# Three gate-weight tiles kept as float16 in DRAM for the start of the second gate stage of a recurrent-plus-FFN layer

## The chip, the cores and the metric

The kernel runs on the 8 cores of one Trainium2 chip. Each core takes one of the eight sequences and runs the same program on its own data; the cores exchange nothing. The metric is the device time of the slowest core in microseconds (us). A change of 2% is what counts as faster or slower.

## The reference

For each sequence (L = 2048 tokens, 2048 features) the layer computes, from the layer-normed input `xn`:

```python
xn = _layernorm(x)
s  = deltanet(xn, Wq, Wk, Wv, Wg, bg, Wo, bo)     # linear recurrent attention, 16 heads of 128
gate = silu(qlinear(xn, wq_gate, s_gate))         # qlinear: (int weight - 128) * scale, 5632 outputs
up   = qlinear(xn, wq_up, s_up)
g  = silu(qlinear(gate * up, wq_down, s_down))    # 5632 -> 2048
out = x + s * g
```

The three FFN weight matrices arrive as int32 numbers from 0 to 255. Those numbers are exact in float16.

## The kernel before, in words

The program is written by hand, engine by engine: each engine's function is a list of instructions with explicit semaphore waits, and its order is the order in the source. Nothing is scheduled at build time. The stages, in order of time:

1. **Projections and recurrence** (to about 866 us). 64 units `w`, each a group of four heads and a block of 128 tokens. TensorE multiplies the normed input by the q, k and v weights (L566) and runs the recurrence; VectorE rotates q and k with tables `rope`, which SyncE loads (L474) two units ahead; GpSimd (POOL) adds the rotated halves (L392, L394) and scales the state (L388). Between its adds, GpSimd also issues the transfers of this stage. In the units of the list `CAST` (10 to 26 and 36 to 48, every second one) it issues a DRAM to DRAM transfer `wdc <- wd`, which turns one tile of down weights from int32 to float16 (L398). In unit 44 SyncE spills the second half of the normed input, float16, to `xn_sp`.
2. **Output projection** (L687), stored to `s_sp`.
3. **Gate stage, twice** (`tp` = 0, 1), each for half of the tokens. The gate and up weights are 44 tiles `m` of 128x4096 (`wgu`, int32, 2 MB each). Function `ffn_weights(m)` on GpSimd loads tile m into one of three buffers `raw` (L426); the transfer casts int32 to float16 on its way. VectorE subtracts 128 (`zero_point`, L1101) and forms sums for a Strassen-like scheme of seven products `p1` to `p7` (L740), each of 8 matmuls of 128x512.
4. **Down stage, twice**, after each gate stage (L825), with weights from `wdc` (L438), then the finishing steps: VectorE multiplies by `s` and adds `x` (L1199, L1202), with tiles that SyncE loads (`ein_s`, `ein_x`, and `ein_l` for the last two of the first half, outputs 30 and 31), and SyncE stores the result (L546).

The change acts at the border between the first down stage and the second gate stage. What happens there:

- SyncE brings the second half of the normed input back, `xr <- xn_sp`, 4 MB in four transfers (L538). The first two signal `xa_in`, the last two `xb_in`. Behind them in the same queue are the four `ein_l` loads.
- GpSimd issues the loads of the tiles m = 44, 45 and 46: `raw(44)` once the down product 6 is through, `raw(45)` once product 3 is through, `raw(46)` once VectorE has done the multiplication for output 30 (it waits `mul_ve`).
- VectorE waits for `xa_in`, forms the first sum of the input (`x_sum`, L1097), subtracts the zero point of tile 44 (L1101) and forms its first weight sum. Then TensorE may start `p1(44)`. `p2(44)` waits `xb_in` as well. `p6(44)` waits until ScalarE has copied the result of `p1` (`keep`, L1434), and ScalarE stands before that in line behind the silu that needs VectorE's last steps of the down stage, one of them after output 30. `p7(44)` needs the weight sum `sum3(44)` (L1126), which VectorE does after output 31 and a third sum of the input.

GpSimd's transfers run in the software queue (q0), SyncE's in the hardware queue (q1); both are served by the same 16 DMA engines.

Of the kernel before, what the change touches and what calls it, by code (L numbers as in the profile page):

```python
# [9 lines left out]
F16 = mybir.dt.float16  # L10
# [25 lines left out]
NB = FKT  # L36
# [23 lines left out]
def build_program():  # L60
    nc = bass.Bass("TRN2", target_bir_lowering=False)

    def ext(name, shape, dt, kind="ExternalInput"):
        return nc.dram_tensor(name, shape, dt, kind=kind).ap()
# [8 lines left out]
    wgu_h = ext("wgu", [NB, 128, 4096], I32)  # L73
# [6 lines left out]
    yt_sp = ext("yt_sp", [NG - 1, 4, 128, HG * 512], BF16, "Internal")  # L80
    s_sp = ext("s_sp", [DT, 128, L], F32, "Internal")
    xn_sp = ext("xn_sp", [128, KT * LH], F16, "Internal")
    wdc = ext("wdc", [NP, 2, 128, 4 * KQ * 128], F16, "Internal")

    def at(name, parts, cols, dt, offset):
# [78 lines left out]
    def n_state(u):  # L164
        return cnt(u, (NC - 1,))
# [25 lines left out]
    with contextlib.ExitStack() as st:  # L191
        def sem(name):
            return st.enter_context(nc.semaphore(name))

        def sems(name, n):
            return [sem(f"{name}{i}") for i in range(n)]
# [24 lines left out]
        raw_in, zero_ve, prep_ve = sems("raw_in", 3), sem("zero_ve"), sem("prep_ve")  # L221
# [7 lines left out]
        wd_in, wz_act = [sems(f"wd_in{i}h", 2) for i in range(2)], sem("wz_act")  # L229
        t_ve, dsum_ve = sem("t_ve"), sem("dsum_ve")  # L230
        plain_mm = sem("plain_mm")
        wdc_out = sem("wdc_out")
        d_mm = {p: sem(f"d{p}_mm") for p in range(1, 8)}
        keep_act, out_ve = sem("keep_act"), sem("out_ve")
        silu_act, mul_ve, add_ve = sem("silu_act"), sem("mul_ve"), sem("add_ve")
# [26 lines left out]
        def raw(m):  # L262

            return (raw0[m // NB], raw1, raw2)[m % NB % 3]
# [75 lines left out]
        def sliced(tp, s):  # L340

            return tp * 14 + s - 1
# [18 lines left out]
        with nc.Block() as blk:  # L361
            @blk.gpsimd
            def _(e):
                def weights(slot, p, g):
                    for hf in range(2):
                        c0 = hf * 8 * 512
                        e.dma_start(wsl[slot][:, c0:c0 + 4096], w_h[p][g, :, c0:c0 + 4096]
                                    ).then_inc(w_in[slot][hf], 16)

                kw = dict(base=0, allow_small_or_imprecise_dtypes=True)  # L370
                e.dma_start(wgb[:], wg_h).then_inc(wg_in, 16)
                weights(0, "k", 0)
                e.iota(t1k[:, 0:128], pattern=[[1, 128]], channel_multiplier=-1, **kw).then_inc(iota_done, 1)
                weights(1, "q", 0)
                weights(2, "v", 0)
                weights(3, "k", 1)
                weights(4, "q", 1)
                for w in range(NU + 2):
                    if w == 3:
                        e.wait_ge(xn_act, 4)  # L380
                        weights(5, "v", 1)
                    u = w - 2
                    if u >= 0 and SEQ[u][1] not in (0, NC - 1):
                        g, c = SEQ[u]
                        s3 = S_f[g % 2][:].rearrange("p (h j) -> p h j", j=129)
                        a0 = c * H + g * HG
                        e.wait_ge(s_add, n_state(u))
                        e.tensor_tensor(s3, s3, aC[:, a0:a0 + HG][:, :, None].broadcast_to([128, HG, 129]),  # L388
                                        ALU.mult).then_inc(s_mul, 1)
                    if w < NU:  # L390
                        e.wait_ge(k_rot, w + 1)
                        e.tensor_tensor(t1k[:], t1k[:], t2k[:], ALU.add).then_inc(k_add, 1)  # L392
                        e.wait_ge(q_rot, w + 1)
                        e.tensor_tensor(t1q[:], t1q[:], t2q[:], ALU.add).then_inc(q_add, 1)  # L394

                    if w in CAST:
                        i = CAST.index(w)
                        e.dma_start(wdc[i // 2, i % 2, :, :], wd_h[i // 2, i % 2, :, :]).then_inc(wdc_out, 16)  # L398
                    if w in (27, 31):
                        o = 0 if w == 27 else 3  # L400
                        e.wait_ge(k_mm, w + 1)
                        weights(o, "k", 2 + o // 3)
                        e.wait_ge(q_mm, w + 1)
                        weights(o + 1, "q", 2 + o // 3)
                        e.wait_ge(v_mm, w + 1)
                        weights(o + 2, "v", 2 + o // 3)
                    if w == 50:
                        e.wait_ge(xt_mm, 2 * NC)
                        e.dma_start(wob[0][:], wo_h[0, :, :]).then_inc(wo_in[0], 16)
                    if w == NU:  # L410
                        e.wait_ge(k_mm, NU)
                        for dt in range(1, 4):
                            e.dma_start(wob[dt][:], wo_h[dt, :, :]).then_inc(wo_in[dt], 16)
                        e.wait_ge(v_mm, NU)
                        e.wait_ge(xn_out, 16)
                        for m in range(2):
                            e.dma_start(raw(m)[:], wgu_h[m, :, :]).then_inc(raw_in[m], 16)
                for dt in range(4, DT):
                    e.wait_ge(wo_mm, 4 * (dt - 3))
                    e.dma_start(wob[dt % 4][:], wo_h[dt, :, :]).then_inc(wo_in[dt % 4], 16)  # L420

                def ffn_weights(m):
                    if m % NB >= 3:
                        e.wait_ge(p4_mm, m - 2)
                        e.wait_ge(prep_ve, 4 * (m - 2))
                    e.dma_start(raw(m)[:], wgu_h[m % NB, :, :]).then_inc(raw_in[m % NB % 3], 16)  # L426

                def down_weights(tp, s):
                    if tp == 0 and s == 0:
                        e.wait_ge(wdc_out, 16 * 2 * NP)  # L430
                    for a in range(2):
                        if s in (2, 3):
                            e.wait_ge(plain_mm, tp * 8 + 4 * (s - 2) + 2 * a + 2)
                        elif s >= 4:
                            e.wait_ge(d_mm[(2, 4)[a]], sliced(tp, s - 2))
                            e.wait_ge(dsum_ve, 4 * sliced(tp, s - 2))
                        c = a * 2 * KQ * 128
                        e.dma_start(wdr[s % 2][:, c:c + 2 * KQ * 128], wdc[s // 2, s % 2, :, c:c + 2 * KQ * 128]  # L438
                                    ).then_inc(wd_in[s % 2][a], 16)

                for tp in range(2):
                    if tp == 0:
                        ffn_weights(2)
                    else:
                        e.wait_ge(d_mm[6], 14)
                        ffn_weights(NB)
                        e.wait_ge(d_mm[3], 14)
                        ffn_weights(NB + 1)
                        e.wait_ge(mul_ve, 2 * DT - 2)
                        ffn_weights(NB + 2)  # L450
                    for i in range(3, NB):
                        ffn_weights(tp * NB + i)
                        if i == 34:
                            down_weights(tp, 0)
                    e.wait_ge(p3_mm, (tp + 1) * NB)
                    down_weights(tp, 1)
                    for s in range(2, 2 * NP):
                        down_weights(tp, s)

            @blk.sync  # L460
            def _(e):
# [14 lines left out]
                def ein_load(n):  # L476
                    dt, c0 = out_at(n)
                    ts, tx, (s_in, _), (x_arrived, _) = ein_of(n)
                    e.dma_start(ts[:], s_sp[dt, :, c0:c0 + 512]).then_inc(s_in, 16)
                    e.dma_start(tx[:], xT_h[dt * 128:(dt + 1) * 128, c0:c0 + 512]).then_inc(x_arrived, 16)  # L480
# [1127 lines left out]
```

## Time and profile before

| quantity | value |
|---|---|
| median of 3 runs | 2741.73 us (2740.58 to 3087.99) |
| profiled execution, its own time | 2740.35 us |
| its span on the slowest core (core 6) | 2738.5 us |
| spans of the 8 cores | 2725.5 to 2738.5 us |
| TensorE busy | 2659.3 us, 97% |
| VectorE, ScalarE, GpSimd busy | 1505.0, 884.4, 332.3 us |
| software queue q0 | 195.11 MB, 38.9% of the 16 DMA engines' span |
| hardware queue q1 | 109.13 MB, 14.5% |

The time is that of the slowest core's span plus some 1.9 us around it. Busy shares say which engine has work nearly always; a wait of TensorE is a direct loss only where TensorE has no slack later on. Megabytes of a queue are counted at the destination, so a tile of `wgu` counts as 1.05 MB although 2.1 MB are read. The DMA rows of a stretch give, for each queue, how much of the 16 engines' time its packets took in that stretch.

### The profile page before, as it was taken

To read this page: it belongs to the slowest core of one execution; us is meant where nothing else is said; L and a number is where in the kernel's file an instruction comes from. 1 tells how busy PE (TensorE), PEld (TensorE's weight loads), DVE (VectorE), ACT (ScalarE), POOL (GpSimd) and SP (SyncE) were. 2 spreads that over 40 slices of the span, in tenths; PEclk is the share of its full clock that TensorE was granted. 3 is DMA by queue.
4 is the path that set the end of the run, shared out by engine and by line. 5 is a ranking of instruction groups with operands and counts; after the bars stand their busy time and mean duration, and the time that the engine had idled before them with its cause. 6 is when DMAs were issued, how large, how long until landed. Compare 5 with 4: busy or idle time off the path is not lost.

```text
span 2738.5 us, 41280 instructions; the slowest of 8 cores (2725.5 to 2738.5 us)
## 1 busy us (share of the span) xinstructions
PE 2659.3 (97%) x14092; PEld 1267.2 (46%) x14092; DVE 1505.0 (55%) x2588; ACT 884.4 (32%) x1191; POOL 332.3 (12%) x398
## 2 busy tenths in 40 slices
PE   5999999999999999999999999998999999999997
PEld 2555555555554444444444444443444444444443
DVE  3767776666665000556555565544665555565554
ACT  3444443333333212222222233332322222233332
POOL 1222223333222000000000000000000000000000
PEclk9999999999999999999999999999999999999999
DMA  9535657756312543455555536777544445435764
GB/s 192 115 65 90 117 100 128 118 79 134 80 61 46 134 114 114 81 88 84 91 88 105 91 79 154 184 200 178 104 82 92 89 82 113 89 80 142 185 187 129
DMA packets 75386, 306.89 MB, mean 112 GB/s; under 512 B 8880, under 2 KB 17200, under 8 KB 55216
## 3 DMA queue, kind: packets, MB, share of 16 engines
q0 software_dynamic: 29072, 195.11, 38.9%
q1 hardware_dynamic: 46112, 109.13, 14.5%
q8 instruction: 120, 1.97, 0.3%
q14 instruction: 82, 0.67, 0.1%
HBM read 409.14 MB, written 67.11 MB: 174 GB/s over the span
## 4 chain that ended last, share of the span: by engine, by line
PE 88%; DMA 4%; DVE 4%; issue 2%; ACT 2%; SPq 0%; DVEq 0%; POOL 0%; ACTq 0%; POOLq 0%
PE pb L740 38%; PE pb L566 19%; PE pb L825 18%; PE pb L687 8%; DMA wsl<-wv 2%; DMA ein_l<-xT 1%; DVE bnst L928 1%; PE pb L629 1%; PE pb L600 1%; PE pb L577 1%; PE pb L609 0%; DVE kb L983 0%; PE pb L619 0%; ACT qkT L1363 0%; PE pb L656 0%
## 5 line engine op out<-in xcount | busy, mean ns | idle before, releaser
L566 PE MATMUL pb<-wsl,xnT 128*128 128x512 bf16 x3072 | 699.8, 381 | 12.8 <-DMA wsl<-wq 5.2
L566 PEld LDWEIGHTS pb<-wsl,xnT 128*128 128x128 f16 x3072 | 292.0, 98 | 336.3 <-issue 20.7
L740 PE MATMUL pb<-xt,raw 128*128 128x512 f16 x1408 | 333.3, 380 | 1.7 <-ACT gset L1446 1.7
L1140 DVE TENSOR_TENSOR glow<-pb,glow 128x512 f32<-128x512 f32 x88 | 60.9, 692 | 369.7 <-PE pb L740 369.7
L1140 DVE TENSOR_TENSOR gset<-pb,gset 128x512 f32<-128x512 f32 x176 | 121.4, 690 | 206.5 <-PE pb L740 148.7
L740 PEld LDWEIGHTS pb<-xt,raw 128*128 128x128 f16 x1408 | 137.6, 98 | 169.6 <-issue 4.6
L825 PE MATMUL pb<-gu,wdr 128*128 128x512 bf16 x968 | 213.2, 379 | 0.0
L740 PE MATMUL pb<-xr,raw 128*128 128x512 f16 x704 | 170.9, 387 | 10.1 <-DVE raw L1101 7.2
L1468 ACT ACTIVATE wdr<-wdr,nzero 128x2816 f16<-128x2816 f16 x64 | 166.2, 2632 | 43.1 <-DMA wdr<-wdc 43.1
L687 PE MATMUL pb<-yto,wob 128*128 128x512 bf16 x768 | 177.5, 381 | 0.0
L426 POOL DMA_DIRECT2D raw<-wgu x86 | 46.3, 538 | 1060.4 <-DVE wsum L1134 518.0
L740 PE MATMUL pb<-xt,wsum 128*128 128x512 f16 x704 | 168.0, 382 | 3.4 <-ACT glow L1434 3.4
L740 PE MATMUL pb<-xr,wsum 128*128 128x512 f16 x704 | 166.4, 379 | 0.9 <-DVE wsum L1126 0.7
L740 PE MATMUL pb<-xnT,wsum 128*128 128x512 f16 x704 | 166.3, 379 | 0.3 <-ACT gset L1440 0.3
L740 PE MATMUL pb<-xnT,raw 128*128 128x512 f16 x704 | 166.1, 379 | 0.0
L825 PEld LDWEIGHTS pb<-gu,wdr 128*128 128x128 f16 x968 | 94.5, 98 | 114.5
L825 PE MATMUL pb<-tsum,wdr 128*128 128x512 bf16 x616 | 137.5, 379 | 0.0
L825 PE MATMUL pb<-gu,dsum 128*128 128x512 bf16 x616 | 137.2, 379 | 0.0
L1446 ACT ACTIVATE gset<-pb 128x512 f32<-128x512 f32 x88 | 52.5, 597 | 251.9 <-PE pb L740 251.9
L971 DVE TENSOR_TENSOR t1q<-pb,rope 128x512 f32<-128x512 f32 x64 | 44.2, 691 | 156.3 <-PE pb L566 156.3
L1190 DVE TENSOR_TENSOR eg<-pb,eg 128x512 f32<-128x512 f32 x102 | 67.6, 687 | 101.0 <-PE pb L825 89.2
L687 PEld LDWEIGHTS pb<-yto,wob 128*128 128x128 bf16 x768 | 75.1, 98 | 91.5 <-issue 2.2
(138 smaller groups left out, 3422.6 us busy)
## 6 DMA issues: line engine op xcount, KB each, us to landing
raw<-wgu POOLq DMA_DIRECT2D x88, 1024.0 KB, 9.8
wdr<-wdc POOLq DMA_DIRECT2D x64, 704.0 KB, 6.7
wdc<-wd POOLq DMA_DIRECT2D x16, 1408.0 KB, 15.9
xb<-x SPq DMA_DIRECT2D x16, 1024.0 KB, 6.1
s_sp<-sst SPq DMA_DIRECT2D x16, 1024.0 KB, 8.3
yT<-eg SPq DMA_DIRECT2D x64, 256.0 KB, 4.3
ein_s<-s_sp SPq DMA_DIRECT2D x62, 256.0 KB, 6.8
ein_x<-xT SPq DMA_DIRECT2D x62, 256.0 KB, 8.2
```

Source lines behind the costliest of these rows:

```text
L426: e.dma_start(raw(m)[:], wgu_h[m % NB, :, :]).then_inc(raw_in[m % NB % 3], 16)
L566: mm = e.matmul(pb[i][:], xcols(k, c), wsl[slot][:, k * 512:(k + 1) * 512], start=(k == 0), stop=(k == KT - 1))
L577: mm = e.matmul(pb[4][0:H, 0:128], wgb[:, k * H:(k + 1) * H], xcols(k, t), start=(k == 0), stop=(k == KT - 1))
L600: mm = e.transpose(pbx[6 - hf][:, (k % 8) * 128:(k % 8 + 1) * 128], xnb[:, k * 128:(k + 1) * 128], identx[:])
L687: mm = e.matmul(wo_bank(dt, tb)[:], wob[dt % 4][:, k * 128:(k + 1) * 128], yT_cols(k, tb), start=(k == 0), stop=(k == KT - 1))
L740: mm = e.matmul(bank[:], wt[:, a + k * 128:a + (k + 1) * 128], x[:, b + k * step:b + k * step + 512], start=(first and k == 0), stop=(k == ...
L825: mm = e.matmul(bank[:], wt[:, a + k * 128:a + (k + 1) * 128], x[:, b + k * step:b + k * step + 512], start=(first and k == 0), stop=(last ...
L971: e.tensor_tensor(halves(t1), p4, cs[:, None, None, :].broadcast_to([128, HG, 2, 64]), ALU.mult)
L1140: e.tensor_tensor(etiles(m)[t][:], bank[:], etiles(m)[t][:], ALU.add).then_inc(signal, 1)
L1190: e.tensor_tensor(eg[t][:], down_bank(tp, down_slot(d, p))[:], eg[kept][:], ALU.add).then_inc(out_ve, 1)
L1446: e.activation(etiles(m)[2][:], bank_a(m)[:], AF.Copy).then_inc(u3_act, 1)
L1468: e.activation(w, w, AF.Identity, bias=nzero[:]).then_inc(wz_act, 1)
```

## The change

A new DRAM tensor `wguc` holds three tiles of gate and up weights as float16. In the units 37, 39 and 41 of the projection stage GpSimd issues one DRAM to DRAM transfer each, `wguc <- wgu`, which casts the tiles 0, 1 and 2. In the second gate stage the tiles 44, 45 and 46 (the same weights as 0, 1 and 2) are loaded from `wguc` instead of `wgu`; the load of tile 44 first waits until the three transfers have landed. The first gate stage is unchanged.

```diff
+    wguc = ext("wguc", [3, 128, 4096], F16, "Internal")
...
-        wdc_out = sem("wdc_out")
+        wdc_out, wguc_out = sem("wdc_out"), sem("wguc_out")
...
+                    if w in (37, 39, 41):
+                        i = (w - 37) // 2
+                        e.dma_start(wguc[i, :, :], wgu_h[i, :, :]).then_inc(wguc_out, 16)
...
-                    e.dma_start(raw(m)[:], wgu_h[m % NB, :, :]).then_inc(raw_in[m % NB % 3], 16)
+                    if m == NB:
+                        e.wait_ge(wguc_out, 16 * 3)
+                    src = wguc if NB <= m < NB + 3 else wgu_h
+                    e.dma_start(raw(m)[:], src[m % NB, :, :]).then_inc(raw_in[m % NB % 3], 16)
```

On GpSimd, in the projection stage, the units 36 and 37 of the kernel before (the number behind a tile's name is its buffer):

```order
L398 DMA wdc<-wd 64x11264
L388 TENSOR_TENSOR S_f_71<-S_f_71,aC 128x516 [waits s_add]
L392 TENSOR_TENSOR t1k<-t1k,t2k 128x512 [waits k_rot]
L394 TENSOR_TENSOR t1q<-t1q,t2q 128x512 [waits q_rot]
L388 TENSOR_TENSOR S_f_71<-S_f_71,aC 128x516 [waits s_add]
```

And the same place now:

```order
L399 DMA wdc<-wd 64x11264
L389 TENSOR_TENSOR S_f_71<-S_f_71,aC 128x516 [waits s_add]
L393 TENSOR_TENSOR t1k<-t1k,t2k 128x512 [waits k_rot]
L395 TENSOR_TENSOR t1q<-t1q,t2q 128x512 [waits q_rot]
L402 DMA wguc<-wgu 32x16384
L389 TENSOR_TENSOR S_f_71<-S_f_71,aC 128x516 [waits s_add]
```

The new transfer stands between GpSimd's last add of a unit and its scaling of the state, as `wdc` does in the even units. It goes in 32 rows of 16384 elements; `wdc` goes in 64 rows of 11264. Nothing else moves on any engine: the other four have the same instructions in the same order.

## Rows read from the trace of the kernel before

**Rows 1.** Page, part 1: busy us (share of the span) xinstructions.
```profile
PE 2659.3 (97%) x14092; PEld 1267.2 (46%) x14092; DVE 1505.0 (55%) x2588; ACT 884.4 (32%) x1191; POOL 332.3 (12%) x398
```

**Rows 2.** Chain of waits, 1855 to 1950 us: start us, us, what.
```profile
1884.46 38.06 DMA ein_l<-xT
```

**Rows 3.** Timeline, core 6, at the border: start, us, engine, line, operation [idle before <-releaser].
```profile
1877.07 4.67 SPq L538 DMA_DIRECT2D xr<-xn_sp  x4
1877.45 0.53 POOL L426 DMA_DIRECT2D raw<-wgu  x1 [20.80 <-PE pb L825]
...
1886.94 0.53 POOL L426 DMA_DIRECT2D raw<-wgu  x1 [8.97 <-PE pb L825]
...
1899.25 2.29 DVE L1097 TENSOR_TENSOR xt<-xr 128x4096 f16<-128x4096 f16 x1 [12.06 <-DMA xr<-xn_sp]
...
1903.04 3.57 PE L740 MATMUL pb<-xr,raw 128*128 128x512 f16 x8 [7.15 <-DVE raw L1101]
...
1909.60 3.57 PE L740 MATMUL pb<-xr,raw 128*128 128x512 f16 x8 [2.99 <-DMA xr<-xn_sp]
...
1913.06 0.53 POOL L426 DMA_DIRECT2D raw<-wgu  x1 [25.59 <-DVE eg L1199]
...
1916.23 0.69 DVE L1202 TENSOR_TENSOR eg<-eg,ein_l 128x512 f32<-128x512 f32 x1 [2.31 <-DMA ein_l<-xT]
...
1919.18 3.57 PE L740 MATMUL pb<-xt,wsum 128*128 128x512 f16 x8 [3.36 <-ACT glow L1434]
...
1922.68 0.69 DVE L1202 TENSOR_TENSOR eg<-eg,ein_l 128x512 f32<-128x512 f32 x1 [2.86 <-DMA ein_l<-xT]
...
1926.43 1.89 PE L740 MATMUL pb<-xr,wsum 128*128 128x512 f16 x8 [0.66 <-DVE wsum L1126]
```

**Rows 4.** Longest wait of TensorE, 1926.5 us to the end: total, times, longest.
```profile
PE pb L740 <- ACT gset L1446: 0.8, 1, 0.8
```

**Rows 5.** DMA queues, 1877 to 1887 us: packets, MB, share of 16 engines.
```profile
q0 software_dynamic: 21, 0.17, 10.3%
```

**Rows 6.** DMA queues, 1887 to 1897 us.
```profile
q0 software_dynamic: 160, 1.18, 66.0%
q1 hardware_dynamic: 155, 1.11, 33.9%
```

**Rows 7.** DMA queues, 1897 to 1907 us.
```profile
q0 software_dynamic: 107, 0.75, 41.9%
```

**Rows 8.** DMA queues, 1917 to 1927 us.
```profile
q0 software_dynamic: 131, 0.98, 50.1%
```

**Rows 9.** Software queue, 2000 to 2100 us (second gate stage: casting loads alone).
```profile
q0 software_dynamic: 1152, 8.39, 44.6%
```

**Rows 10.** Software queue, 1700 to 1800 us (down stage: float16 loads `wdr<-wdc` alone).
```profile
q0 software_dynamic: 1728, 8.65, 29.4%
```

**Rows 11.** Windows, core 6: us, busy of each engine, PEclk, DMA share, GB/s.
```profile
1905.00:1910.00 5.00, 2.01 (x6) 0.45 (x5) 1.94 (x4) 1.12 (x2) 0.00 (x0) 0.50 0.93 260
```

**Rows 12.** Timeline of core 0: its `p1(44)`.
```profile
1899.16 1.89 PE L740 MATMUL pb<-xr,raw 128*128 128x512 f16 x8 [3.03 <-DVE raw L1101]
```

**Rows 13.** Timeline of core 4: its `p7(44)`.
```profile
1917.98 1.89 PE L740 MATMUL pb<-xr,wsum 128*128 128x512 f16 x8 [1.41 <-DVE wsum L1126]
```

**Rows 14.** Windows, core 6, the units 36 to 43 of the projection stage.
```profile
538.00:635.00 97.00, 97.00 (x645) 51.17 (x643) 62.77 (x145) 34.66 (x57) 31.28 (x30) 1.00 0.62 115
```

**Rows 15.** Timeline, core 6, units 37 and 38.
```profile
555.05 1.05 POOL L388 TENSOR_TENSOR S_f<-S_f,aC 128x516 f32<-128x516 f32 x1 [4.42 <-DVE S_f L1048]
...
561.33 12.37 SPq L474 DMA_DIRECT2D rope<-rope  x2
...
567.82 0.69 DVE L971 TENSOR_TENSOR t1k<-pb,rope 128x512 f32<-128x512 f32 x1 [0.52 <-PE pb L566]
```

**Rows 16.** Line L398, 500 to 700 us: `wdc<-wd`, issue to landing.
```profile
DMA to landing us min/median/max: 15.1/15.5/17.6
```

**Rows 17.** Line L474, 624 to 648 us: `rope`, the slowest beside `wdc`.
```profile
DMA to landing us min/median/max: 8.0/8.5/9.0
```

## The prediction

> **What bounds the kernel now.** I read the page first: TensorE is busy 97% of the span [rows 1], so only a stretch where it stands still, or runs slow, can give time back. I then read its waits. Behind the start-up they are few, and the largest group lies at the border between the first down stage and the second gate stage. The timeline of the slowest core, 6, shows them [rows 3]: 7.15 us before `p1(44)`, 2.99 us before `p2(44)`, 3.36 us before `p6(44)`, 0.66 us before `p7(44)`. Behind them no wait of TensorE is longer than 0.8 us until the end [rows 4], so what `p7(44)` gains, the end gains.
>
> What ends these waits is the DMA. `p1(44)` starts 3.79 us after VectorE gets the first half of the input (1899.25, after 12.06 us idle, released by `xr<-xn_sp`), and those 3.79 us are the input sum and the zero point. `p2(44)` is released by the second half itself (1909.60). `p6(44)` hangs on ScalarE, which waits for VectorE, which waits for `ein_l` (1916.23); `p7(44)` hangs on `sum3`, which VectorE does after the last `ein_l` (1922.68). The chain of waits says the same in one row: 38.06 us of `ein_l<-xT` from issue to landing [rows 2]. These are all transfers of one hardware queue, in one order: `xr`, then `ein_l`.
>
> That queue is slow because it shares the 16 engines. From 1887 to 1897 us the software queue took 66.0% of them and the hardware queue 33.9%: full. Both moved almost the same number of packets, 160 and 155 [rows 6]. So packets alternate, and a cast packet costs twice as much engine time. The software queue's packets are the tiles 44 and 45, cast from int32.
>
> The Trainium skill, DMA: Bandwidth & Descriptors, section on queues, rings and completion order, says that each DMA engine goes round between queues packet by packet. By that rule, the trace agrees: 160 against 155.
>
> **The change, part by part.**
>
> *The price of a tile.* Cast loads alone: 44.6% of 100 us for 8.39 MB, 5.32 us of all engines per MB, 5.57 us per tile of 1.05 MB [rows 9]. In the crowd: 6.60 us for 1.18 MB, 5.59 us per MB [rows 6]. No row shows a plain float16 load of this tile. The nearest are `wdr<-wdc`, float16 from DRAM on the same queue, 29.4 us for 8.65 MB, 3.40 us per MB [rows 10], and `xr`, float16 on the other queue with rows of the same 8 KB, 3.39 us for 1.11 MB, 3.05 us per MB [rows 6]. Against casts that saves 36% (3.40 against 5.32) to 45% (3.05 against 5.59). I take 40%, between the two since one has the queue and the other the row size.
>
> The skill's HBM Reference, overview table, gives a core about 358 GB/s when both cores of a pair stream. If that limit on the bytes read set both prices, an estimate from it is a saving of 50%, since half of the bytes are read; the 14.6 us below would then give 7.3 us instead of 5.8.
>
> *The first half of xr, core 6.* Before it lands at 1899.2 the software queue holds the engines 10.3% of 10 us [rows 5], 6.60 us [rows 6] and 41.9% of 2.2 us [rows 7]: 1.03 + 6.60 + 0.92 = 8.55 us. 40% of that is 3.4 us. `p1(44)` starts at 1899.6 and its wait falls from 7.15 to about 3.7 us. TensorE's last down product ends at 1895.9 (1903.04 less 7.15), so the gain is real.
>
> *The second half.* Before 1909.6 both tiles are wholly through: 0.17 + 1.18 + 0.75 = 2.10 MB in 1.03 + 6.60 + 4.19 = 11.8 us [rows 5 to 7]. 40% is 4.7 us: `p2(44)` at 1904.9. The `ein_l` for output 30 follows in the same queue, so `p6(44)` moves by the same 4.7 us.
>
> *The third tile.* It is issued at 1913.06, behind `mul_ve`, and crowds only the last `ein_l` (1922.68). From 1917 to 1922.5 the software queue takes 50.1% [rows 8], 2.8 us; 40% is 1.1 us. It too is needed only later: its zero point has no wait now.
>
> *Sum.* `p7(44)` moves by 4.7 + 1.1 = 5.8 us, with 36% and 45% of 14.6 us as ends: 5.3 to 6.6 us.
>
> *The clock.* The granted clock is 0.50 from 1905 to 1910 us [rows 11], 1.2 of 2.4 GHz, after the 7.15 us standstill, and a product takes 3.57 instead of 1.89 us. On core 0, after a wait of 3.03 us, `p1(44)` ran in 1.89 us [rows 12]. So with 3.7 us core 6 may keep its clock there. I count nothing: `p2`, `p6` and `p7` each wait for something else, so a faster product makes a longer wait. At most `p6` and the `p1(45)` behind it would save 3.4 us (two times 1.68), if VectorE were early enough; from below, nothing lets a shorter standstill cost more.
>
> *Added in the projections.* Three issues of some 0.53 us, as those of tiles [rows 3], on GpSimd, between its last add and its scaling of the state. Before that scaling it idles 4.42 us in the odd unit 37 [rows 15], so nothing queued behind (the scaling, the next adds, and VectorE and ScalarE behind these) moves; without that gap it would be 3 x 0.53 = 1.6 us. The transfers: `wdc` takes 15.5 us for 1.44 MB [rows 16], so at its rate 11.3 us for 1.05 MB. A pair of units is 24.1 us long and now carries 26.8 us of transfers, so the software queue falls some 3 us behind in each of three pairs and recovers in unit 43, when nothing is added. Behind it on that queue stand only later `wdc`, read 800 us on. TensorE is busy 97.00 of 97.00 us there [rows 14], covered by the lead of `rope`, the only loads that this stage needs: issued at 561.33, read one unit (12.04 us, the spacing of the two in that row) after 567.82, a lead of 18.5 us [rows 15], against landings of at most 9.0 us beside `wdc` [rows 17]. Cost: nothing.
>
> *The wait on `wguc_out`.* One semaphore test on GpSimd 1200 us after the landing; `raw(44)` and `raw(45)` are behind it, and not late. Nothing.
>
> So 5.8 us less. Profiled execution 2740.35 - 5.8 = 2734.5 us. It lies 1.4 us under the median of the runs, 2741.73, so the median should be 2735.9 us. The other cores have the same waits in other shares, and the change is the same on each.
>
> **Rivals.**
>
> *No gain: the transfer is hidden anyway.* The wait is for `xr`, not for the tile. If the hardware queue had a pace of its own, faster neighbours would only finish earlier. For it: the waits name `xr`. Against: the engines are full and the packets alternate [rows 6]. It gives 2741.7 us, 1 either way.
>
> *More gain.* Core 4 comes out of the same border 8.45 us earlier (`p7(44)` at 1917.98 against 1926.43) [rows 13, 3], with its first half landed before TensorE needed it. If the shorter standstill keeps the clock and the chain falls into that order, core 6 gets its 8.45 and the third tile's 1.1 us, and with the 3.4 us of the clock at most 13 us: 2728.7 to 2732.2.
>
> *Slower: the tables come late.* The 32 rows of `wguc` are two per engine, at 11.3 us some 5.6 us each, against 3.9 us for each of `wdc`'s four (15.5 / 4). Now transfers also follow each other without a gap. If a `rope` load had to wait for a whole `wguc` and a whole `wdc`, 26.8 us, VectorE would stand 8.3 us beyond the lead and TensorE with it; once gives 2750, in all three pairs 2767 us. It decides from a landing of 18.5 us on. Against: eight rows per engine alternating with `wdc`'s would already land after 31 us, and the slowest took 9.0 [rows 17]; at 5.6 us instead of 3.9 that becomes 13.
>
> The skill's rule of turns by packet, quoted above, is what speaks for this one: larger packets, longer turns.
>
> **Numbers.** Forecast 70% (2732.5 to 2739), no gain 14%, more gain 10%, slower 6%. The range takes in the forecast, no gain and most of more gain: 2730 to 2742.5 us. About 2%, 55 us, is what a measurement of this kernel can tell from no change; only more than the slow rival's worst would pass it: faster 1%, same 98%, slower 1%.
>
> **What would show it.** The three loads should land in under 14 us; the software queue's share from 1887 to 1897 should fall to about 55% with more packets of both queues; the first half of `xr` about 1896 and the second about 1905 on core 6; waits before `p1(44)` near 3.7 us; TensorE still without a wait in units 36 to 43, `rope` under 15 us. I am wrong if the plain load costs what the cast did (step one), or if `p7(44)` moves less than `xr` does, because VectorE's own work then sets it, or if `rope` lands after 18 us.

## The result and the profile after

The changed kernel takes 2734.8 us, the kernel before 2741.41 us (medians of 17 runs each); the ratio is 0.9975 with a 95% interval of 0.9966 to 0.9983, so 6.8 us less (4.7 to 9.3). That is inside the range and 1.1 us under the forecast. By the 2% bound the two are the same. Ratios, and the mean spans of a core given below, leave out the executions, or the groups of four cores (0 to 3, 4 to 7), that ran at a lower clock than the others.

The page of the changed kernel, the span and part 1 (compare [rows 1]), then the software queue over the whole span of core 6:

```profile
span 2731.7 us, 41284 instructions; the slowest of 8 cores (2721.5 to 2731.7 us)
...
PE 2658.9 (97%) x14092; PEld 1270.9 (47%) x14092; DVE 1504.0 (55%) x2588; ACT 884.0 (32%) x1191; POOL 333.6 (12%) x401
```
```profile
q0 software_dynamic: 29216, 198.26, 39.3%
```

The software queue moves 3.15 MB more than before (195.11), the three casts. Its share of the engines' span rose from 38.9% to 39.3% on core 6, and fell from 39.0% to 38.3% on core 1. Line numbers are 7 higher than before in the functions that follow. The slowest core is now core 1; I compare core 6 with core 6.

The timeline of core 6 at the border (start, us, engine, line, operation, [idle before <-releaser]), to be read against [rows 3]:

```profile
1878.45 4.49 SPq L545 DMA_DIRECT2D xr<-xn_sp  x4
...
1897.08 2.29 DVE L1104 TENSOR_TENSOR xt<-xr 128x4096 f16<-128x4096 f16 x1 [8.39 <-DMA xr<-xn_sp]
...
1900.87 3.57 PE L747 MATMUL pb<-xr,raw 128*128 128x512 f16 x8 [3.48 <-DVE raw L1108]
...
1905.45 3.57 PE L747 MATMUL pb<-xr,raw 128*128 128x512 f16 x8 [1.00 <-DMA xr<-xn_sp]
...
1911.51 0.69 DVE L1209 TENSOR_TENSOR eg<-eg,ein_l 128x512 f32<-128x512 f32 x1 [1.74 <-DMA ein_l<-xT]
...
1914.49 1.89 PE L747 MATMUL pb<-xt,wsum 128*128 128x512 f16 x8 [3.32 <-ACT glow L1441]
1915.77 0.69 DVE L1209 TENSOR_TENSOR eg<-eg,ein_l 128x512 f32<-128x512 f32 x1 [1.28 <-DMA ein_l<-xT]
...
1917.95 1.89 PE L747 MATMUL pb<-xr,raw 128*128 128x512 f16 x8 [1.57 <-ACT raw L1511]
1919.67 1.89 PE L747 MATMUL pb<-xr,wsum 128*128 128x512 f16 x8
```

From top: the input loads, VectorE's first input sum, `p1(44)`, `p2(44)`, the step of output 30 that `p6(44)` stands behind, `p6(44)`, the step of output 31 that `p7(44)` stands behind (both wait for `ein_l`), `p1(45)` and `p7(44)`. The wait before `p1(44)` is 3.48 us instead of 7.15, that before `p2(44)` 1.00 instead of 2.99. `p6(44)` waits as long as before (3.32), 4.7 us earlier, but runs in 1.89 us where it took 3.57, and `p1(45)` has a wait of its own, on its zero point. The border itself begins 1.5 us later: the last down product ends at 1897.39 (1900.87 - 3.48) instead of 1895.89. Distances are therefore counted from that end.

| us from the end of the last down product | p1(44) | p2(44) | p6(44) | p7(44) |
|---|---|---|---|---|
| core 6, before | 7.15 | 13.71 | 23.29 | 30.54 |
| core 6, after | 3.48 | 8.06 | 17.10 | 22.28 |
| mean of 8 cores, before | 4.52 | 11.42 | 20.32 | 27.29 |
| mean of 8 cores, after | 1.39 | 5.19 | 13.92 | 19.67 |

The last column, "the path" from here on, is 7.6 us shorter in the mean. The border itself begins 1.05 us later in the mean of the two profiled executions (1896.21 and 1897.26). That leaves 6.6 us; the mean span of the 8 cores fell by 6.8 (2732.9 to 2726.2). Of the 1.05 us, half a microsecond on core 6 is explained below. The rest need not come from the change: `e10` below has no casts, and its border begins at 1897.08 in the mean.

Core 0 shows what bounds the border on the cores whose first half of `xr` lands in time. Its waits of TensorE, 1888 to 1935 us (us in total, times, longest):

```profile
PE pb L747 <- ACT glow L1441: 5.4, 1, 5.4
PE pb L747 <- DMA xr<-xn_sp: 0.8, 1, 0.8
```

Its 5.6 us on `xr` became 0.8. What is left is `p6(44)`, behind ScalarE's copy and the silu and VectorE steps ahead of that. On seven of the eight cores this is now the longest wait, 4.0 to 5.8 us. The wait of the input turned into a wait of the finishing work.

The DMA queues of core 6 from 1887 to 1897 us (packets, MB, share of 16 engines), against [rows 6]:

```profile
q1 hardware_dynamic: 256, 1.73, 51.5%
q0 software_dynamic: 225, 1.71, 47.2%
```

The software queue now takes 4.72 us for 1.71 MB, 2.76 us per MB; it took 5.59. The engines are still full, with more packets of both queues in the same time, and the hardware queue brings 1.73 MB instead of 1.11. Counted by what is read, an int32 tile twice, the two queues together read 3.47 MB in these 10 us before (2 x 1.18 + 1.11) and 3.44 MB now (1.71 + 1.73): the same.

The projections changed too. The units 36 to 43 on core 6 (us, busy of PE, PEld, DVE, ACT, POOL, PEclk, DMA share, GB/s), against [rows 14]:

```profile
538.00:635.00 97.00, 96.36 (x633) 51.28 (x644) 62.76 (x146) 34.65 (x56) 32.73 (x32) 1.00 0.93 137
```

The DMA share rose from 0.62 to 0.93. The `rope` loads of this stretch on core 6, from issue to landing (min/median/max us), were at most 9.0 us before [rows 17] and are now:

```profile
DMA to landing us min/median/max: 1.8/6.9/23.0
```

VectorE waited for the slowest, by the timeline, and TensorE for VectorE, by the waits of TensorE from 600 to 700 us:

```profile
657.54 0.69 DVE L978 TENSOR_TENSOR t1k<-pb,rope 128x512 f32<-128x512 f32 x1 [5.60 <-DMA rope<-rope]
```
```profile
PE pb L658 <- DVE Am L1018: 0.5, 1, 0.5
```

So a wait of 5.6 us on VectorE cost TensorE 0.5.

The kernel before has such a table too, on core 4 of the same execution: its slowest load landed after 20.1 us, and VectorE waited there, from 600 to 720 us:

```profile
DVE t1k L971 <- DMA rope<-rope: 2.7, 1, 2.7
```

It is one core of eight before, and five of eight now (landings of 19.0 to 23.0 us).

### The profile page after: what moved, and what is told of

Same layout as the page of the kernel before. It is cut to its first block, busy times and chain, and to the rows that moved or that the text cites. A ratio compares the mean times of both kernels' runs of the same rounds, so it can differ in the third digit from the quotient of the medians.

```text
span 2731.7 us, 41284 instructions; the slowest of 8 cores (2721.5 to 2731.7 us)
## 1 busy us (share of the span) xinstructions
PE 2658.9 (97%) x14092; PEld 1270.9 (47%) x14092; DVE 1504.0 (55%) x2588; ACT 884.0 (32%) x1191; POOL 333.6 (12%) x401
## 3 DMA queue, kind: packets, MB, share of 16 engines
q0 software_dynamic: 29216, 198.26, 38.3%
## 4 chain that ended last, share of the span: by engine, by line
PE 89%; DVE 4%; DMA 3%; issue 2%; ACT 2%; SPq 0%; DVEq 0%; POOL 0%; another core or an unknown queue 0%; ACTq 0%; POOLq 0%
PE pb L747 38%; PE pb L573 20%; PE pb L832 18%; PE pb L694 8%; DMA wsl<-wq 1%; DVE bnst L935 1%; DMA ein_l<-xT 1%; PE pb L636 1%; PE pb L607 1%; PE pb L584 1%; DMA ein_x<-xT 1%; PE pb L616 0%; DVE kb L990 0%; PE pb L663 0%; ACT qkT L1370 0%
```

## The experiments

Times are ratios to the kernel before with 95% intervals, from runs on one chip with it. "The path" is the mean of the 8 cores in one execution, as in the table above. "Mean span" is that of a core over all runs; of two such means, a difference of 1 us is about the least that counts.

### The casts alone, and the tiles one at a time

All three start from the changed kernel, and change which tiles are read from `wguc`; the three casts stay.

```diff
-                    src = wguc if NB <= m < NB + 3 else wgu_h
+                    src = wgu_h                                   # e1_cast_only
+                    src = wguc if NB <= m < NB + 2 else wgu_h     # e2_44_45
+                    src = wguc if m == NB + 2 else wgu_h          # e3_46
```

> The three casts stay in the projections, but all tiles are loaded from wgu as before: one part alone. My theory (the gain is DMA time at the border, the casts are hidden): the time of before, ratio 1.000 within 0.001, mean path from the last down product to p7(44) 27.3 us as before. Rival (the added traffic costs something in the projections, some of the 1.1 us by which the border starts later in the changed kernel): ratio 1.0004 to 1.0010, the border again 1 us later.

Measured: 1.0004 (0.9994 to 1.0013), path 27.74, mean span 2733.94 us, in the kernel before 2733.95. The casts cost nothing that can be measured in the end. The border is that of the kernel before, so its path of 27.74 against 27.29 shows how far two executions differ: some 0.5 us. But VectorE waited for `rope` on all 8 cores, 3.3 to 5.5 us. Core 0, its waits from 600 to 720 us:

```profile
DVE t1k L978 <- DMA rope<-rope: 5.4, 1, 5.4
...
PE pb L658 <- DVE Am L1018: 0.3, 1, 0.3
```

> Only tiles 44 and 45 come from wguc. My theory (they crowd xr and the first ein_l; the third only the last ein_l): most of the gain, the path to p7(44) 20.5 to 21.5 us against 27.3 before and 19.7 with all three, ratio 0.9977 to 0.9980. Rival (each tile counts alike, a third each): path 22.2 us, ratio 0.998.

Measured: 0.9974 (0.9963 to 0.9985), path 20.22. The first two tiles give 7.1 of the 7.6 us. In this profile core 4 shows something else: a long wait in the projections. Its waits, 600 to 700 us:

```profile
DVE t1k L978 <- DMA rope<-rope: 16.5, 2, 14.8
...
PE pb L658 <- DVE Am L1018: 9.6, 1, 9.6
```

The spill `xn_sp` was issued only at 633.63 us there, behind that wait, so it can't be its cause. The DMA of the stretch in which this table was issued, 598 to 610 us on core 4 (queues as above, then issues: KB each, us from issue to landing):

```profile
q0 software_dynamic: 66, 1.42, 103.1%
q1 hardware_dynamic: 147, 0.11, 3.2%
...
wguc<-wgu POOLq DMA_DIRECT2D x1, 1024.0 KB, 21.7
...
rope<-rope SPq DMA_DIRECT2D x1, 64.0 KB, 32.2
```

A 64 KB load took 32.2 us while the casts held all engines (the share passes 100% since a packet is counted whole where it begins). This is the slower rival's mechanism, on one core.

> Only tile 46 comes from wguc. My theory: xr and p2(44) do not move (p2 11.4 us behind the last down product, as before), p7(44) gains 1 to 2 us, ratio 0.9993 to 0.9997. Rival (a third each): 2.5 us, ratio 0.9991. Rival (VectorE's own order sets p7, not the last load): 0 us.

Measured: 1.000 (0.999 to 1.001), path 26.16: 1.1 us shorter than before. With `e1` beside it, 1.6; with all three against `e2`, 0.55. The third tile is worth something between half a microsecond and one and a half of the path, hardly more than two executions differ by, and under what the time can show.

### Is it the bytes read, or the cast?

```diff
-    wguc = ext("wguc", [3, 128, 4096], F16, "Internal")
+    wguc = ext("wguc", [3, 128, 4096], BF16, "Internal")
```

The loads now cast again, from bfloat16 to float16, but read 2 bytes per element. The integers from 0 to 255 are exact in both.

> wguc is bfloat16 instead of float16 (0 to 255 are exact in it), so the loads of tiles 44 to 46 still cast, but read 2 bytes an element. If the price of a load is its bytes read: 2.9 us of all engines per MB as in the changed kernel, the same path of 19.7 us and ratio 0.9975. If the price is the cast itself: 5.6 us per MB, 27.3 us and ratio 1.000.

Measured: 0.9981 (0.9971 to 0.9992), path 20.07. The software queue of core 6 from 1882 to 1912 us, first before, then the changed kernel, then this one:

```profile
q0 software_dynamic: 288, 2.10, 39.4%
```
```profile
q0 software_dynamic: 291, 2.12, 19.8%
```
```profile
q0 software_dynamic: 289, 2.11, 18.8%
```

The same megabytes cost 11.8 us from int32, 5.9 from float16 and 5.6 with a cast from bfloat16. The cast from bfloat16 adds nothing to the price; the price goes by the bytes read, and it halves.

### What holds the rest of the border

First, does tile 45 crowd `xr` at all? It is held back until `xr` has landed.

```diff
                         e.wait_ge(d_mm[3], 14)
+                        e.wait_ge(xb_in, 32)
                         ffn_weights(NB + 1)
```

> On the changed kernel: the load of tile 45 also waits until both halves of xr have landed, so it no longer crowds xr. My theory (bytes in the queue ahead decide): the second half of xr lands 1 to 2.5 us earlier and its wait before p2(44) (1.0 us on core 6) goes, but tile 45 (1.05 MB, 3 us of all engines) now crowds the ein_l loads instead, so p6(44) and p7(44) do not gain: path to p7(44) 19.7 us or up to 1.5 us more, ratio 0.9975 to 0.9982. Rival (xr is the only thing that counts): the path shortens with xr, 17.5 us, ratio 0.9967.

Measured: 0.9991 (0.9981 to 1.0002), path 24.51. `p6(44)` came at 11.05 instead of 13.92, so the crowding by tile 45 was real, but then the tile was late itself, and `p1(45)` stands ahead of `p7(44)` on TensorE. Core 0, waits of TensorE:

```profile
PE pb L748 <- ACT raw L1512: 7.0, 1, 7.0
```

Neither theory had this wait in it, and the forecast of at most 21.2 us was missed. Next, VectorE's order: the two steps that wait for the last `ein_l` loads move behind more and more of the work that TensorE needs. Cumulatively, on VectorE (first diff); `e9` also moves ScalarE's zero point of tile 45 ahead of the last silu of the down stage (second diff):

```diff
                     add_s_x(n + 1)
-                    if tp == 0:
-                        add_s_x(n + 2)
                     combine(tp, d, c11, 2, c11)
                     if tp == 0:
                         sum2(NB)
-                        add_s_x(n + 3)            # e7: n+2 and n+3 go here
                         x_sum(1, 2)
                         sum3(NB)
                         sum4(NB)                  # e8: behind this line
                         sum1(NB + 1)
+                        add_s_x(n + 2)            # e9: behind this line
+                        add_s_x(n + 3)
```
```diff
-                            e.wait_ge(raw_in[1], 16 * 16)
-                            e.activation(raw(m + 1)[:], raw(m + 1)[:], AF.Identity, bias=nzero[:]
-                                         ).then_inc(zero_act, 1)
...
+                    if tp == 0:
+                        e.wait_ge(raw_in[1], 16 * 16)
+                        e.activation(raw(NB + 1)[:], raw(NB + 1)[:], AF.Identity, bias=nzero[:]
+                                     ).then_inc(zero_act, 1)
                     down_silu(tp, NP - 1, 3, 9)
```

> On the changed kernel: VectorE does the last combine of the down stage and sum2(44) before the finishing step of output 30, so that p6(44) does not hang on the first ein_l. My theory: p6(44) starts 2.5 to 3.5 us earlier (path 13.9 to about 11), p7(44) does not move, since it still stands behind output 31: path 19.7 us, ratio 0.9975, the wait moved from p6 to p7 or p1(45). Rival (p6 sets the rest): p7(44) moves with it, path 16.7 us, ratio 0.9964.

Measured: 0.998 (0.9971 to 0.9989), path 19.69. `p6(44)` came at 11.08, 2.8 us earlier, and the path did not move. The wait went to `sum3`, which is still behind the `ein_l` steps. Core 0, waits of TensorE:

```profile
PE pb L747 <- DVE wsum L1133: 4.2, 1, 4.2
```

> As the one before, and the finishing steps of outputs 30 and 31 stand behind sum4(44): no input of p6(44) or p7(44) hangs on an ein_l load any more. My theory (the ein_l landings are what is left of the border): p6(44) at 11, p7(44) at 15.5 to 17 us, then bound by ScalarE's zero point of tile 45; ratio 0.9962 to 0.9968. Rival (the last loads only come later in the chain): the wait goes to p5(45) or p4(44), which need outputs 30 and 31 done, or to the stores of eg; ratio 0.9975 as the changed kernel.

Measured: 0.9963 (0.9948 to 0.9977), path 17.29. That wait is gone and the next is ScalarE's zero point of tile 45, on core 6:

```profile
PE pb L747 <- ACT glow L1440: 2.2, 1, 2.2
PE pb L747 <- ACT raw L1510: 1.6, 1, 1.6
```

> As the one before, with sum1(45) ahead of the finishing steps and ScalarE's zero point of tile 45 (3.7 us) moved ahead of the last silu of the down stage, into its idle time. My theory: p1(45) waits for nothing, p7(44) at 14.5 to 16 us behind the last down product, p4(44) then waits about 1 us for the input's fourth sum; ratio 0.9957 to 0.9963, the fastest of all. Rival (as before: the stores or the landings of ein_l set p4): ratio 0.9968 or more.

Measured: 0.9965 (0.995 to 0.998), path 15.61. On core 6 one wait of TensorE is left at the border:

```profile
PE pb L747 <- ACT glow L1440: 2.4, 1, 2.4
```

Each step shortened the path or moved its wait to the one named next; from 19.67 to 15.61 in three. The mean spans are 2727.0, 2723.7 and 2723.0 us for `e7`, `e8` and `e9`, and 2733.3 for the kernel before: `e8` gains, and the last step has nothing to show in the time. It was to be the fastest of all at 0.9957 to 0.9963, and is not. On four cores TensorE now waits 1.3 us behind `p7(44)`, for the input's fourth sum.

> The kernel before (no float16 tiles, no casts) with the order of e9: last combine, sums of tile 44 and sum1(45) ahead of the finishing steps of outputs 30 and 31, zero point of tile 45 ahead of the last silu. If the gains of float16 tiles and order add: the path to p7(44) is 27.3 less some 4 us = 23 us, ratio 0.9985, and e9 owes 0.9975 of its 0.9965 to the tiles. If the order alone does it (the DMA landings no longer matter once nothing hangs on ein_l): 17 us or less, ratio 0.9968.

This is the kernel before with the order of `e9`: no casts, int32 loads. Measured: 0.9984 (0.9944 to 1.0025), path 20.44, 6.9 us shorter than before, between the two forecasts. But the mean span is 2732.2 us against 2732.5 of the kernel before: the time did not follow the path. Core 6, waits of TensorE:

```profile
PE pb L742 <- DMA xr<-xn_sp: 5.9, 1, 5.9
PE pb L742 <- DVE wsum L1119: 3.7, 1, 3.7
PE pb L742 <- DVE xt L1099: 2.5, 1, 2.5
PE pb L742 <- DVE raw L1103: 1.2, 1, 1.2
```

The waits of 2.5 and 3.7 us stand behind `p7(44)`, which starts at 1915.99 there: the first ends at 1922.13, the second at 1929.41. VectorE's steps with `ein_l` now stand ahead of that work. From `p7(44)` to the end of the span the eight cores take 814.0 us in the mean, where the kernel before takes 809.4 and the other kernels 808.6 to 810.9. So 4.6 of the 6.9 us come back behind the point at which the path is counted, and "what `p7(44)` gains, the end gains" fails for this kernel.

Tiles alone give 6.8 us of time, order alone nothing that can be seen (0.3 us of mean span), and both 10.3 (`e9` against the kernel before). The order pays only once the tiles are cheap.

### Where the casts may stand

```diff
-                    if w in (37, 39, 41):
-                        i = (w - 37) // 2
+                    if w in (51, 58, 61):                 # e11; e12 is e9 with this
+                        i = (51, 58, 61).index(w)
+                    if w in (43, 45, 47):                 # e13, in its place
+                        i = (w - 43) // 2
```

Units 51, 58 and 61 are behind the last `wdc`; units 43, 45 and 47 stand round the spill of unit 44.

> The changed kernel with its three casts in units 51, 58 and 61 instead of 37, 39 and 41, where the DMA engines are nearly idle, away from the spill of unit 44. My theory (in the changed kernel the spill, 4 MB, shares the engines with a software queue that has fallen behind, and the rope table behind it in SyncE's queue lands after up to 23 us): VectorE has no wait for rope longer than 3 us on any core, the border begins 0 to 1 us earlier on average, ratio 0.9971 to 0.9976. Rival (the waits for rope are the spill's alone): they stay at 1.5 to 5.6 us, ratio 0.9975 or above.

Measured: 0.9971 (0.9941 to 1.0002), path 19.33, mean span 6.3 us under the kernel before, no more than with the casts in their old place. No wait for `rope` on any core, and on core 0 the tables landed in little time (538 to 700 us):

```profile
DMA to landing us min/median/max: 1.7/3.1/6.5
```

> The order of e9 and the casts of e11 together, the version I would keep. My theory: both gains, path to p7(44) 15.6 us, no wait for rope over 3 us, ratio 0.9955 to 0.9965. Rival (no more to be had than in e8 and e9): 0.9965.

Measured: 0.9952 (0.9922 to 0.9982), path 15.25, no wait for `rope`: 13 us less than before (5 to 21). The mean span is 2723.2 us, 9.3 under the kernel before and 3.0 under `e11` on the same chip, so the order adds some 3 us to what the tiles give. Against the changed kernel itself the intervals of the ratios overlap.

> The changed kernel with the casts in units 43, 45 and 47, that is next to the spill of unit 44: the suspected cost made larger. My theory: the rope tables come later, waits of VectorE for rope of 5 to 15 us on most cores and in more than one unit, beyond the slack that TensorE has there (some 5 us), so TensorE loses 0 to 10 us a core and the border begins 2 to 6 us later; ratio 0.998 to 1.000. Rival (the tables' delay has nothing to do with the casts): waits as in the changed kernel, ratio 0.9975.

Measured: 1.0041 (1.0013 to 1.0069), slower than before by 11 us, and the mean span is 11.1 us longer. Every core waited for `rope` once, 21.7 to 23.7 us, and TensorE lost 16.5 to 18.6. Core 0, waits from 600 to 720 us, and its spill and its tables from issue to landing:

```profile
DVE t1k L978 <- DMA rope<-rope: 21.7, 1, 21.7
...
PE pb L658 <- DVE Am L1018: 16.6, 1, 16.6
```
```profile
DMA to landing us min/median/max: 47.1/47.1/47.1
```
```profile
DMA to landing us min/median/max: 1.7/4.2/39.2
```

The sum agrees: some 17.4 us lost in the projections less the 6.8 gained at the border is 10.6. The loss was larger than I had expected. The table that is issued next behind the spill shows why. On core 0 (us):

| | spill, issue to landing | that table | table behind the spill's landing |
|---|---|---|---|
| before | 17.2 | 5.8 | 0.2 |
| casts late (`e11`) | 15.0 | 3.8 | 0.5 |
| changed kernel | 21.9 | 20.0 | 9.7 |
| casts at the spill (`e13`) | 47.1 | 39.2 | 3.7 |

In none of the profiled executions, on no core, did this table land before the spill; it came 0.2 us behind it at the least. The Trainium skill, DMA: Bandwidth & Descriptors, section on queues, rings and completion order, says that on one engine the descriptors of a hardware queue are taken in ring order; these landings agree. But the spill isn't all: where the table came 9.7 us behind it, at 655.5 us, it landed 0.2 us behind a `wdc` that had been issued 1.3 us after it, and in `e13` 0.2 us behind a `wguc`. Over all profiled executions, 65 such tables came more than 3 us behind the spill, and 61 of them landed within 1.6 us of the landing of a `wdc` or `wguc`. That the large packets of the cast hold them is argued from these times; no run varied it.

Wait and loss differ by nearly the same amount everywhere: 21.7 and 16.6, 14.8 and 9.6, 5.4 and 0.3, 5.6 and 0.5. VectorE has 5.1 us of slack there. The lead of `rope` is 39.2 - 21.7 = 17.5 us, so TensorE begins to lose at a landing of 17.5 + 5.1 = 22.6 us.

## Why the prediction was right, and where it wasn't

**The bound.** Right for this change. Waits at the border on one hardware queue, crowded by the software queue; what `p7(44)` gains, the end gains: 7.6 us of path less 1.05 of a later border against 6.8 in the spans. It is no rule for other changes: in `e10` the end gained next to nothing of 6.9 us.

**The price of a tile: mis-sized.** I took 40% off, between 36% (`wdr<-wdc`) and 45% (`xr`). Measured: 5.59 to 2.76 us per MB, 51%; 50% over the 30 us. Neither neighbour had the price of this tile: `wdr`'s rows are shorter, and `xr` is on another queue; which of the two made the difference was not tried. What fits is the casts' own price, since they read 4 bytes per element: half of the bytes, half of the price. `e4` shows it. The estimate in the prediction by the Trainium skill, HBM Reference, section Specifications (TRN2), a saving of 50% and 7.3 us instead of 5.8, came nearer than my sum; this trace agrees with it in size, 51%, though no run varied that limit itself.

**First half of `xr`, 3.4 us; second half and `p6(44)`, 4.7 us.** Core 6 gained 3.67, 5.65 and 6.19 us. The 50% alone would make these 4.3, 5.9 and 5.9. The wait before `p1(44)` was forecast at 3.7 us and is 3.48. In absolute time the halves came at 1897.1 and 1905.4 for a forecast of 1896 and 1905, since the loads were issued 1.4 us later.

**Third tile, 1.1 us.** Measured 1.1 (`e3` against before) and 0.55 (the change against `e2`), where two executions of one border differ by 0.45. Not contradicted. (What releases its load is the thirtieth multiplication, that is output 29 where the outputs 30 and 31 are counted from 0.)

**The sum, 5.8 us of path.** Core 6 gained 8.3, all cores 7.6, outside my 5.3 to 6.6. On core 6 the last step with `ein_l` (1922.68, now 1915.77) came 8.4 us nearer to the end of the down product, of which half the price makes 7.3; the other 1.1 was not traced. The forecast of the time came out 1.1 us off, nearer than its terms: 1.8 us too little path stands against a border that began 1.05 us later, and that second part was luck.

**The clock, nothing: missed by about 1 us, both ways.** On core 6 `p1(44)` and `p2(44)` still run at 3.57 us. But from 1910 to 1915 us the granted clock is 1.00 (2.4 GHz), where it was between 0.50 and 0.83 from 1910 to 1925 us before, and `p6(44)` and `p1(45)` take 1.89 us each instead of 3.57 and 3.08. For `p6(44)` that is worth nothing, since `p1(45)` then waits 1.57 us for its zero point. For `p1(45)` it is worth 1.2 us, since `p7(44)` follows it without a wait. So without the clock core 6 would have gained 7.1 us and not 8.3, though the transfers allowed 8.4 (an estimate from these rows). On core 0 it goes the other way: `p6(44)` takes 3.57 us after its 5.44 us of waiting, `p1(45)` 2.68, and `p7(44)` follows without a wait, which costs up to 0.8 us. The "more gain" rival needed the clock back from `p1(44)` on and the first half of `xr` there before TensorE wanted it; core 6 had neither, and 2734.8 us lies above its 2728.7 to 2732.2.

**The casts, nothing: right in the time, wrong in the reason.** This is the step that failed. I expected `rope` within 13 us and said I would be wrong if it landed after 18. It landed after 23.0 on core 6 and after 19.0 to 20.2 on four others. I had put the lead at 18.5 us and thought of the casts as the only neighbours. Four things were missing:

- `wguc` lands after 12.0 to 16.2 us, not 11.3, so the software queue falls further behind than 3 us per pair. The forecast that it recovers by unit 43 fails: from 622 to 634 us it holds 33.7% of core 6's engines where it held 14.6%.
- The spill of unit 44, 4 MB, then lands after 27.7 us on core 6 instead of 18.1, and a table stands behind it in the same queue.
- The 9.0 us were read on core 6 alone. On core 4 of the same execution that table landed after 20.1 us behind a spill of 22.2, with no cast added; in `e10`, also without, core 1 has 19.9.
- What covered it was VectorE's 5.1 us of slack, which I had not counted.

**The slower rival.** I gave it 6%, and argued from landings of 9.0 us that it doesn't occur. What spoke for it was the rule of turns by packet in the Trainium skill, DMA: Bandwidth & Descriptors, section on queues, rings and completion order. It does occur, on single cores. Over the nine profiled executions with the casts in the units 37, 39 and 41, TensorE lost more than 1 us to `rope` on three of 72 cores: 9.6 and 1.2 us (`e2`), 5.3 us (`e7`). For the 9.6 the table needed 32.2 us, for the 5.3 it needed 26.8. I had priced this at 26.8 us for one whole cast of each kind, and at 31 us for eight turns; the runs don't tell these two apart. The rival also let TensorE lose all of VectorE's wait, 8.3 us at 26.8; it lost 5.3 of 10.5. `e13` shows that a cast placed badly makes the kernel slower on every core, and `e11` that a quiet place takes the waits away. What decides in which execution a core falls into it stays open.

**Packets alternate.** 160 to 155 before; afterwards 225 to 256 on core 6, so the hardware queue gets somewhat more than every second packet; why was not tried. The forecast of "about 55%" for the software queue was 47.2%, because of the price.

**The loads land in under 14 us.** Mostly: medians of the three loads of 11.1 to 12.6 us, but the first took 15.5 to 16.6 on the cores 1, 3, 5 and 6.

**No gain.** Excluded: `e1` and `e3`, without the first two tiles, give 1.000, and `e2` with them 0.9974.

## What to carry to other kernels

Here a casting load cost what it read: to find what a narrower source would save, scale the casting load's own price by the bytes read (from 4 bytes to 2 was tried here) rather than take a neighbour's. Before a transfer is put into a stage where it "costs nothing", look up what each queue holds behind its next large transfer, and with how much lead plus slack of the engine that reads it; here 64 KB behind a 4 MB spill decided between nothing and 17 us. And where waits stand in a chain, one that is removed shows the next (`xr`, then the `ein_l` steps, then the zero point of the next tile). Such a gain has to be counted to the end of the span: here the order alone shortened the path by 6.9 us and the time by nothing, and only on top of the cheaper tiles was the order worth some 3 us.

## What of the hardware was unexpected

- A load from bfloat16 with a cast to float16 costs the engines 5.6 us for 2.11 MB, a plain float16 load 5.9 for 2.12: this cast has no price of its own.
- With the cheaper packets of the software queue the two queues no longer took turns one for one: 225 to 256 on core 6.
- A 64 KB load on the hardware queue took 32.2 us beside casts from DRAM to DRAM (`e2`, core 4), with nothing large ahead of it in its own queue (the next store, 512 KB, was issued 0.4 us behind it).
